# Two scaled fp16 parts instead of three bf16 parts for the inputs of a bidirectional recurrence

**Profile.** How to read it: one execution, slowest core, us unless ns; L and a number is a source line. 1 busy time by engine, 2 the same in 40 slices (tenths; PEclk the granted TensorE clock), 3 DMA queues, 4 the chain that set the end, 5 groups by cost and what they waited for, 6 DMA issues and landing times. The chain is left out here.

```text
span 3248.0 us, 126772 instructions
## 1 busy us (share of the span) xinstructions
PE 3007.5 (93%) x50228; PEld 2288.1 (70%) x50228; DVE 2528.4 (78%) x12081; ACT 1750.7 (54%) x5562; POOL 1044.8 (32%) x2518
## 2 busy tenths in 40 slices
PE   6799999999857989999999999999999998589987
PEld 2366665665513349999999999999999997255654
DVE  5699999999755658888888888888888888597772
ACT  2599999999703154444444444444444445144443
POOL 2377777777600102222222222222222222000000
PEclk9899999999968975555555555555555555689999
DMA  2323333333220000000000000000000000000000
GB/s 63 95 90 117 103 103 115 103 105 116 68 77 20 0 2 4 4 4 4 4 4 4 4 4 4 4 4 4 4 4 4 4 4 4 11 1 1 1 5 15
DMA packets 48217, 104.73 MB, mean 32 GB/s; under 512 B 11305, under 2 KB 18793, under 8 KB 47692
## 3 DMA queue, kind: packets, MB, share of 16 engines
q1 hardware_dynamic: 31756, 45.08, 4.8%
q0 software_dynamic: 13824, 50.34, 4.3%
q10 hardware_dynamic: 2112, 2.05, 0.3%
HBM read 84.06 MB, written 13.37 MB: 30 GB/s over the span
## 5 line engine op out<-in xcount | busy, mean ns | idle before, releaser
L539 PE MATMUL g_zr<-g_hp,g_wp 97*128 97x4 f16 x24576 | 1073.3, 171 | 3.3 <-DVE g_hp L589 3.3
L539 PEld LDWEIGHTS g_zr<-g_hp,g_wp 97*128 97x128 f16 x24576 | 947.9, 107 | 89.1 <-DVE g_hp L589 4.9
L640 POOL COPY s_y<-g_hs 96x8 f32<-96x8 f32 x2048 | 404.7, 198 | 1211.8 <-DVE g_hs L591 1211.8
L627 ACT ACTIVATE g_e<-g_n 96x8 f32<-96x8 f32 x2048 | 358.0, 175 | 560.6 <-DVE g_n L576 560.6
L589 DVE TENSOR_TENSOR_SCAN g_hp<-g_gates,g_e 96x16 f16<-96x16 f32 x2048 | 385.9, 188 | 272.4 <-ACT g_e L627 179.8
L517 PE MATMUL g_zr<-s_inner,g_wi 96*128 96x64 bf16 (+1 forms) x6144 | 571.2, 234 | 3.1 <-DVE g_hs L566 3.1
L624 ACT ACTIVATE g_gates<-g_zr 96x16 f32<-96x16 f32 x2048 | 401.4, 196 | 244.7 <-PE g_zr L539 244.7
L546 PE MATMUL g_n<-g_hp,g_wp 97*128 97x8 f16 x8192 | 520.2, 174 | 0.0
L892 DVE CUSTOM_DVE_ANT_0 a_negated<-a_scores,a_mask 128x1024 f32<-128x1024 f32 x384 | 468.1, 1219 | 60.4 <-PE a_scores L810 60.0
L918 ACT ACTIVATE a_probs<-a_negated,a_negmax 128x1024 f32<-128x1024 f32 x384 | 442.4, 1152 | 18.3 <-DVE a_negmax L892 8.6
L576 DVE TENSOR_TENSOR_SCAN g_n<-g_gates,g_n 96x24 f32<-96x24 f32 x2048 | 420.5, 205 | 7.8 <-ACT g_gates L624 7.8
(11 more groups left out here) (310 smaller groups left out, 3261.3 us busy)
## 6 DMA issues: line engine op xcount, KB each, us to landing
a_mask<-in_L_mask POOLq DMA_DIRECT2D x96, 512.0 KB, 5.5
a_k<-k_rows SPq DMA_DIRECT2D x96, 144.0 KB
a_q<-q_rows SPq DMA_DIRECT2D x96, 72.0 KB
o_parts<-a_o_sb SPq DMA_DIRECT2D x384, 18.0 KB
o_part<-o_parts SPq DMA_DIRECT2D x32, 192.0 KB
q_rows<-r_parts SPq DMA_DIRECT2D x12, 192.0 KB
k_rows<-r_parts SPq DMA_DIRECT2D x4, 576.0 KB, 3.6
out_x<-x SPq DMA_DIRECT2D x4, 384.0 KB, 3.0
```

The lines of the kernel that those rows point to most:

```text
L539: mm = pe.matmul(zr_bank[u, k][:, 1 - g, d, :, at], wp[0:97, part, (2 * u + d) * NG + g, :], hp[u][0:97, d * NB:(d + 1) * NB, e], start=False,
L627: act.activation(e1[u][:, :, 0], tn[u, k][:, :, 2], ACT.Tanh, scale=to_tanh).then_inc(n_and_zh[u], 1)
L640: po.tensor_copy(yv[:, 2 * u:2 * u + 2, :, token:token + 1], h.unsqueeze(3)).then_inc(y_ok[u], 1)
```

**Old kernel.**

| what | value |
|---|---|
| median time of 3 runs | 3248.55 us (3248.31 to 3249.37) |
| time of the profiled execution, its span | 3249.77 us, 3248.0 us |
| PE, PEld, DVE, ACT, POOL busy | 3007.5, 2288.1, 2528.4, 1750.7, 1044.8 us |
| matmuls on h for the gates (L539) | 24,576, 1073.3 us busy, 171 ns each |
| matmuls on h for n (L546) | 8,192, 520.2 us busy, 174 ns each |
| projections of the inputs (L517), r and z / n | 6,144 and 3,072, 571.2 and 293.1 us busy |
| granted clock in the loop | 0.50 of full speed |
| PE busy from 1800 to 2000 us | 200.00 us (5,408 matmuls) |
| first and last matmul of the loop on h | 1199.0 us, 2752.0 us |

**Task.**

```python
def _gru_dir(x, wih, whh, bih, bhh, reverse):      # x: 4 x 1024 x 192, h: 96 wide
    gx = jnp.einsum('blc,gc->blg', x, wih) + bih   # 3 gates x 96
    def step(hprev, gxt):
        gh = hprev @ whh.T + bhh
        r = jax.nn.sigmoid(gxt[:, :h] + gh[:, :h])
        z = jax.nn.sigmoid(gxt[:, h:2 * h] + gh[:, h:2 * h])
        n = jnp.tanh(gxt[:, 2 * h:] + r * gh[:, 2 * h:])
        hn = (1.0 - z) * n + z * hprev
...
def _L1_conv_ref(x, ...):
    xn = _layernorm(x, ln_g, ln_b)
    xz = jnp.einsum('bhwc,dc->bhwd', xn, w_in).reshape(B, H * W, -1)
    x_inner, z = jnp.split(xz, 2, axis=-1)
    fwd = _bigru(x_inner, ...)                     # two directions
    bwd = jnp.flip(_bigru(jnp.flip(x_inner, 1), ...), 1)   # two more
    y = jax.nn.silu(fwd + bwd) * jax.nn.silu(z)
    y = jnp.einsum('bld,cd->blc', y, w_out).reshape(B, H, W, C)
    return x + y
```

**Patch.** Inputs and weights are split into a high and a low fp16 part, and three products are formed instead of six (high x high, high x low, low x high). As fp16 has a small range, inputs and weights are scaled by powers of two: the scale of the inputs comes from a bound on them (from the layernorm's gain and offset and the input weights), and that of the weights from the largest magnitudes of all three weight tensors. Where one maximum was sought before, four are now.

```diff
-PRODUCTS = ((0, 0), (0, 1), (1, 0), (1, 1), (0, 2), (2, 0))
+PRODUCTS = ((0, 0), (0, 1), (1, 0))
+REACH = 9.85
...
-                wi=sb("wi", [C + 2, 2, 3, ND * NG, 128], BF), wp=sb("wp", [C + 1, 2, ND * NG, 128], H16),
-                unscale=sb("unscale", [C, 2]))
+                wi=sb("wi", [C + 2, 2, 2, ND * NG, 128], H16), wp=sb("wp", [C + 1, 2, ND * NG, 128], H16),
+                unscale=sb("unscale", [C, 2]), of_x=sb("of_x", [C + 2, 1], mybir.dt.int32))
...
 def down_and_gates: ScalarE
-            act.activation(magnitude, whole, ACT.Abs).then_inc(absolute, 1)
-            act.wait_ge(step, 8)
+            act.activation(gain_size[:, :], gates["gain"][:, :], ACT.Abs).then_inc(absolute, 1)
+            act.activation(offset_size[:, :], gates["offset"][:, :], ACT.Abs).then_inc(absolute, 1)
+            act.activation(w_in_size[:, :], w_in[:, 0:2 * C], ACT.Abs).then_inc(absolute, 1)
+            act.activation(magnitude[0][0:C + 1], whole, ACT.Abs).then_inc(absolute, 1)
+            act.activation(magnitude[1][:, :, :], wih[1][:, :, :], ACT.Abs).then_inc(absolute, 1)
+            act.wait_ge(magnitude_read, 1)
+            act.activation(magnitude[0][0:C], wih[0][:, :, :], ACT.Abs).then_inc(absolute, 1)
+            act.wait_ge(whh_scaled, 1)
             act.activation(wp[:, 0, :, 0:C], whole, ACT.Copy).then_inc(high, 1)
...
-            for k in range(2):
-                act.wait_ge(rest0, k + 1)
-                act.activation(wi[0:K[k], k, 1, :, 0:C], rests[k][:, :, :], ACT.Copy).then_inc(part1, 1)
...
 down_and_gates: TensorE
                     if b == 0 and k == 0:
-                        pe.wait_ge(step, 1)
-                        pe.wait_ge(ident_ok, 3)
-                        pe.matmul(in_row[:, 0:C + 1], row_max[:, :], ident[:, :], start=True,
+                        pe.wait_ge(reached, 1)
+                        for m in range(2):
+                            mm = pe.matmul(bound[:, m:m + 1], w_in_size[:, m * C:(m + 1) * C], reach[:, :],
+                                           start=(m == 0), stop=True, skip_group_check=True)
+                        mm.then_inc(bounded, 1)
+                    if b == 0 and k == 1:
+                        pe.wait_ge(reduced, 3)
+                        pe.wait_ge(magnitude_read, 1)
+                        pe.wait_ge(ident_ok, 4)
+                        pe.matmul(in_rows[:, 0:C + 2], row_max[:, :], ident[:, :], start=True,
                                   stop=True).then_inc(turned, 1)
...
+                    if b == 1 and k == 0:
+                        pe.wait_ge(picked, 2)
+                        pe.matmul(everywhere, ones[:, :], on_diagonal[:, :], start=True, stop=True).then_inc(sent, 1)
...
 project_and_split
-                    act.activation(parts(h, b)[0], product[h][:, :], ACT.Copy).then_inc(part0, 1)
-                for h in range(2):
-                    act.wait_ge(rest0, 2 * b + h + 1)
-                    act.activation(parts(h, b)[1], y[:, h, cols(b)], ACT.Copy).then_inc(part1, 1)
+                    act.activation(parts(h, b)[0], product[h][:, :], ACT.Identity, scale=by).then_inc(part0, 1)
...
-                    ve.tensor_tensor(y[:, h, cols(b)], product[h][:, :], parts(h, b)[0],
-                                     ALU.subtract).then_inc(rest0, 1)
-                for h in range(2):
-                    ve.wait_ge(part1, 2 * b + h + 1)
-                    ve.tensor_tensor(parts(h, b)[2], y[:, h, cols(b)], parts(h, b)[1], ALU.subtract)
+                    ve.scalar_tensor_tensor(parts(h, b)[1], product[h][:, :], by, parts(h, b)[0], ALU.mult,
+                                            ALU.subtract).then_inc(split, 1)
...
 gru_block: GpSimd, beside the layernorm
-                    po.memset(inner[C:C + 2, 1, 0, :, :], 1.0)
-                    po.memset(inner[C:C + 2, 1, 1:3, :, :], 0.0)
+                    po.memset(inner[C:C + 2, 1, 0, :, :], 1.0).then_inc(ones_ok, 1)
+                    po.memset(inner[C:C + 2, 1, 1, :, :], 0.0)
+                    po.wait_ge(ones_ok, 1)
+                    po.tensor_scalar(inner[C:C + 2, 1, 0, :, :], inner[C:C + 2, 1, 0, :, :], gates["of_x"][C:C + 2, 0:1].bitcast(F), None,
+                                     ALU.mult)
```

More of the change, by code:

```diff
@@ L356, in down_and_gates @@
     K = GATE_ROWS
-    wi, wp, unscale, wih, whh = (gates[n] for n in ("wi", "wp", "unscale", "wih", "whh"))
+    wi, wp, unscale, of_x, wih, whh, w_in = (gates[n] for n in ("wi", "wp", "unscale", "of_x", "wih", "whh", "w_in"))
     recycle(nc)
@@ L361, in down_and_gates @@
         sem = lambda n: c.enter_context(semaphore(nc, f"g_{n}"))
[L362 to L365, removed]
+        magnitude = [tmp(f"magnitude{k}", [C + 2, ND * NG, C]) for k in range(2)]
@@ new lines, in down_and_gates @@
+        w_in_size, gain_size, offset_size, reach = tmp("w_in_size", [C, 2 * C]), tmp("gain_size", [C, 1]), \
+            tmp("offset_size", [C, 1]), tmp("reach", [C, 1])
+        ident, ones = tmp("ident", [C + 2, C + 2]), tmp("ones", [4, C + 2])
+        row_max, largest, on_diagonal = tmp("row_max", [C + 2, 4]), tmp("largest", [4, 1]), tmp("on_diagonal", [4, 4])
+        power = tmp("power", [C + 2, 4], I32)
+        wider, divisor = tmp("wider", [C + 2, 1]), tmp("divisor", [C + 2, 1])
+        scale, negated = tmp("scale", [C + 2, 1], I32), tmp("negated", [C + 2, 1])
@@ L366, in down_and_gates @@
+        of_wih, of_wih_negated = tmp("of_wih", [C + 2, 1]), tmp("of_wih_negated", [C + 2, 1])
         ring = 3
         product = [c.enter_context(nc.psum_tensor(f"{tag}_product{k}", [C, L], F)) for k in range(ring)]
-        in_row, everywhere = (c.enter_context(nc.psum_tensor(f"g_{n}", s, F))
-                              for n, s in (("in_row", [1, BANK]), ("everywhere", [C + 2, BANK])))
+        in_rows, small = (c.enter_context(nc.psum_tensor(f"g_{n}", s, F))
+                          for n, s in (("in_rows", [4, BANK]), ("small", [C + 2, BANK])))
@@ L370, in down_and_gates @@
+        everywhere, bound = small[:, 0:4], small[0:C, 8:10]
         ready, taken = sem("down_ready"), sem("down_taken")
-        ident_ok, absolute, step, turned, sent, high = map(sem, ("ident_ok", "absolute", "step", "turned", "sent", "high"))
-        part0, rest0, part1 = map(sem, ("wi_part0", "wi_rest0", "wi_part1"))
+        ident_ok, absolute, magnitude_read, reached, bounded, reduced, turned, picked, sent, high = map(
+            sem, ("ident_ok", "absolute", "magnitude_read", "reached", "bounded", "reduced", "turned", "picked", "sent",
+                  "high"))
@@ L373, in down_and_gates @@
+        guarded, floored, widest, divided, scaled_by, whh_scaled, wih_scaled, part0 = map(
+            sem, ("guarded", "floored", "widest", "divided", "scaled_by", "whh_scaled", "wih_scaled", "wi_part0"))
         block = c.enter_context(nc.Block())
-        whole, magnitude = whh[:, :, :], rests[1][0:C + 1]
+        whole = whh[:, :, :]
         @block.gpsimd
@@ L388, in _ @@
             act.wait_ge(gates["loaded"], 16 * GATE_LOADS)
-            act.activation(magnitude, whole, ACT.Abs).then_inc(absolute, 1)
-            act.wait_ge(step, 8)
+            act.activation(gain_size[:, :], gates["gain"][:, :], ACT.Abs).then_inc(absolute, 1)
[6 more added lines that the diff above has]
+            act.wait_ge(whh_scaled, 1)
             act.activation(wp[:, 0, :, 0:C], whole, ACT.Copy).then_inc(high, 1)
             for k in range(2):
-                act.wait_ge(step, 9 + k)
+                act.wait_ge(wih_scaled, k + 1)
                 act.activation(wi[0:K[k], k, 0, :, 0:C], wih[k][:, :, :], ACT.Copy).then_inc(part0, 1)
-            for k in range(2):
-                act.wait_ge(rest0, k + 1)
-                act.activation(wi[0:K[k], k, 1, :, 0:C], rests[k][:, :, :], ACT.Copy).then_inc(part1, 1)
         @block.tensor
@@ L426, in add @@
                                         ALU.add, ALU.add).then_inc(taken, 1)
-            ve.wait_ge(absolute, 1)
-            ve.tensor_reduce(row_max[:, :], magnitude, AX.XY, ALU.max).then_inc(step, 1)
+            ve.wait_ge(absolute, 3)
+            ve.scalar_tensor_tensor(reach[:, :], gain_size[:, :], REACH, offset_size[:, :], ALU.mult,
+                                    ALU.add).then_inc(reached, 1)
+            ve.wait_ge(ident_ok, 2)
+            ve.wait_ge(absolute, 4)
+            ve.tensor_reduce(row_max[0:C + 1, 0:1], magnitude[0][0:C + 1], AX.XY, ALU.max).then_inc(magnitude_read, 1)
@@ L430, in _ @@
+            ve.wait_ge(absolute, 5)
+            ve.tensor_reduce(row_max[:, 1:2], magnitude[1][:, :, :], AX.XY, ALU.max).then_inc(reduced, 1)
+            ve.wait_ge(bounded, 1)
+            ve.tensor_reduce(row_max[0:C, 3:4], bound, AX.X, ALU.max).then_inc(reduced, 1)
+            ve.wait_ge(absolute, 6)
+            ve.wait_ge(magnitude_read, 1)
+            ve.tensor_reduce(row_max[0:C, 2:3], magnitude[0][0:C], AX.XY, ALU.max).then_inc(reduced, 1)
+            add(0)
             ve.wait_ge(turned, 1)
```

(53 more changed lines are left out.)

23 lines of the change are left out of this document (6 added, 17 removed).

**After the run.** The edit hardly moved the run time (-0.31%).

| what | before | after |
|---|---|---|
| median time | 3248.55 us (8 runs, 3248.03 to 3250.32) | 3240.27 us (8 runs, 3226.10 to 3243.72) |
| ratio of the times | | 0.9969, 95% interval 0.9955 to 0.9983 |
| profiled execution, its span | 3249.77 us, 3248.0 us | 3242.03 us, 3240.3 us |
| PE, PEld, DVE, ACT, POOL busy | 3007.5, 2288.1, 2528.4, 1750.7, 1044.8 us | 2935.7, 2137.8, 2523.0, 1736.1, 1051.5 us |
| projections of r and z, first chunk and loop | 6,144 | 3,072 |

What follows compares the result with a forecast made beforehand. The prediction took the loop's chain between engines (matmuls on h, Sigmoid, scan, Tanh, scan) as the bound, with projections in its gaps. Outside the loop, -3.5 - 0.8 + 0.4 made about -4 us: 3244.6 us, range 3240 to 3249 us.

Steps and rivals of the forecast that it cites:

- no change at the bound of 0.2%: Whole kernel: time within 0.2% of before, chance 0.76; faster by more 0.16, slower by more 0.08.
- TensorE looks full, but the projections fill gaps, so halving them gives 0 us in the loop: Recurrent loop: the chain between engines alone sets the step, 1.51 us with projections and 1.52 without, so halving gives 0 us.
- 0 us in the loop, give or take 3 us, and nothing for the rest of the kernel: Loop of 1,024 steps: 0 us, give or take 3 us; outside it, only the change's own terms were counted.
- -3.5 us for the first chunk: Ahead of the loop: 144 projections stand alone on TensorE for 7.06 us; 72 take about 3.5 us, so -3.5 us.
- -0.8 us in the tail of the split: Splitting the inputs: two ScalarE and two VectorE operations fewer per batch, but only the tail shrinks, by about 0.8 us.
- +0.4 us beside the down projection: Weight preparation beside the down projection: more Abs, reductions and small operations, four large ones fewer; +0.4 us for a later last addition.
- The feared standstill of TensorE until the maxima are there: Down projection: TensorE waits for three maxima, some 9 us more, 3254 us; chance of slower by over 0.2% was 0.08.
- GpSimd's extra multiply: Layernorm: GpSimd's extra multiply of the ones rows ends inside it; no term in the sum.

**Why the prediction was wrong, and what of it held.**

About 4 of the 8.3 us have a cause that is shown, and it is the one forecast: of the 144 matmuls on the inputs ("projections") that are issued ahead of the loop, 72 are gone, and those left took 3.66 us instead of 7.06. With the shorter tail of the split, the stretch from the down projection to the loop took 93.0 to 93.6 us in four profiles of the changed kernel and 97.3 to 97.5 us in three of the kernel before. The forecast had 3244.6 us, 4 less, called it no change at the bound of 0.2%, and the measured medians have 8.3 us less, 0.31%. For the other 4 us no cause is shown.

**TensorE looks full, but the projections fill gaps, so halving them gives 0 us in the loop.** As a mechanism this was right. A further cut from three products to one moved the loop by 0.1 us (1570.38 to 1570.24), and the recurrent layer by itself had loops of 1547.7 us before and 1548.7 after. It was read from the last chunk, whose steps of 1.52 us have no projections in them. That reading was sound for the question, though it could not show how close the edge was: with five projections behind the first half of a step instead of four, the same work took 3290.9 us. A cycle runs through both halves, from the low part of h of one half over TensorE's queue, Sigmoid and scan of the other half and back. By the steps of a kernel with six and seven projections in it (1.613 and 1.667 us), it takes 1.507 us with four, an estimate at 0.053 us for each projection, against 1.511 to 1.517 us for the step. Projections behind the second half are not in this cycle: with two behind the first half and seven behind the second, the kernel before took the same time as with four and five (ratio 1.0002 in each of two measurements).

**0 us in the loop, give or take 3 us, and nothing for the rest of the kernel.** This is the step that failed: the sum had only the terms of the change itself, took the step's length as a fixed property of the program, read from one execution, and put every other stretch at no difference. The runs showed that none of this is fixed. The unchanged kernel itself had loops of 1574.3, 1573.7 and 1571.0 us in three profiles, the changed one from 1570.3 to 1573.7 in four. Outside the loop, the last two layers, which nobody touched, took 424.3 to 431.5 us, and all that lies ahead of the down projection took 1098.0 to 1103.5 us. The first pair of profiles had the longest loop of the kernel before and the shortest of the changed one, and so showed 4.0 us in the loop that are not shown to be the change's. Steps of 1.511 to 1.517 us came with three and with six products alike (six: 1.5171, 1.5165, 1.5138, 1.5115, 1.5166, and 1.5111 and 1.5161 with two projections behind the first half and seven behind the second; three: 1.5133, 1.5166, 1.5133, 1.5135, 1.5125, 1.5133). The means are 1.5147 and 1.5138 us, 0.9 us over the loop, which such a spread doesn't tell from nothing.

**-3.5 us for the first chunk.** Measured -3.4 (7.06 to 3.66). The size hangs on the clock: most of these matmuls ran at a granted clock of 0.50, one every 0.053 us; where all of them had the full clock, 144 took 4.25 us.

**-0.8 us in the tail of the split, +0.4 us beside the down projection.** Measured -0.76 (from the input projection to the first chunk, 33.79 to 33.03) and +0.39 (from the down projection to the layernorm, 23.31 to 23.70). The feared standstill of TensorE until the maxima are there, 9 us with what follows from it, didn't come. The longest distance between two matmuls of the down projection is 0.83 us after and 0.78 before, and small matmuls for the maxima and the bound now stand between them in three places instead of two. GpSimd's extra multiply cost nothing either, the layernorm taking 33.25 and 33.18 us.

**A term that was missing.** The output projection and the preparation behind it took 43.8 to 44.0 us before and 44.7 to 44.8 after. 0.25 us of the difference lie in the preparation, in every profile, and why was not traced. The rest goes with the clock: the granted clock rose from 0.50 to full 5.2 to 6.0 us behind the first matmul of the output projection before, and 6.6 to 6.8 us behind it after. With each product of the changed kernel formed twice it rose at 4.6 us in one profile, and the stretch took 43.7 us.

**What stays open.** With everything but the recurrent layer and the feed-forward part before it left out, the change was worth 4.8 us, standard error 0.7, near the forecast. In the whole kernel it was worth 8.3 us in the first measurement, and 3.6, 6.6 and 8.1 us in the medians of three later ones. So up to 3.5 us more come in the whole kernel than the part by itself explains, and on one chip none. The spread of the times alone doesn't explain that: in the other three measurements the 95% interval of the ratio ends at 0.9983 to 0.9985, which is 4.9 to 5.5 us less. Profiles of the whole kernels, three and four in number, differ by 6.5 us in their mean spans: 4.1 us ahead of the loop, where every profile agrees, and 1.8 in the loop and 2.1 ahead of the down projection, where the values of the two kernels overlap. The last two layers were not shorter after, 429.5 us against 428.9 in the mean.

The clock has a part in it that is not settled. The shortest executions of the changed kernel in its four measurements, 3226.10, 3229.16, 3231.13 and 3229.17 us, have the highest mean granted clocks there, 0.722, 0.721, 0.721 and 0.722, where most others have 0.718 to 0.720. Over all executions the changed kernel's mean was 0.7191 and 0.7188 on the two chips where it gained 6.6 and 8.1 us, against 0.7179 for the kernel before, and 0.7196 against 0.7195 on the chip where it gained 3.6. But less work at the lower level raises the mean too, and the changed kernel with its products formed twice had 0.7198 against 0.7178 and gained only 4.4 us. That the changed kernel gets more of the full clock since its stages start at another moment relative to the clock's changes (the last two layers begin 5 to 9 us sooner) is a guess that was not tried. The Trainium skill says in "TensorE: Matmul & The Clock Gate", section "What's actually happening", that the window by which the clock is set is free-running and doesn't start anew with a kernel, so that the same kernel has differing numbers of slow matmuls; the 69.3 and 82.7 us at the lower level for the same code agree with that.

**Which variant helps.** None of those tried beats the changed kernel clearly. With one product only, which leaves out part of the precision, it was 3242.5 us against 3241.7. The kernel before with its first three bf16 products alone, which is coarser too, took 3232.2 us against 3234.7 for the changed kernel, with spreads of 11 to 12 us.

**What to carry to other kernels.**

An engine that shows 100% busy in a latency-bound loop may still be free: compare the loop's period where its extra work is present with a stretch where it is absent, and then add one unit of that work to see how far the edge is; here the first gave 0 and the second 42 us. A difference of a few microseconds between two traces is only the change's where it stands in every profile of either kernel, as the 97.3 to 97.5 against 93.0 to 93.6 us ahead of the loop do; and even then the clock's share is to be looked up, as in the 0.9 us of the output projection. A second and third profile of the unchanged kernel cost little and would have shown 3 us in the loop and 7 us in the last layers that are nobody's. Where the rest of the kernel has such a spread, cut it away and time the part.

**What the runs showed that was not expected.**

- A loop of 1,024 dependent steps has a step that differs from execution to execution by up to 5 ns with the same program (1.5115 and 1.5166 us), within 1.511 to 1.517 us for all programs that the cycle through both halves doesn't slow. In one trace of these, chunks of 16 steps agree within 0.09 us.
- 64-column matmuls with their own weights followed each other every 0.053 us in the loop at a granted clock of 0.50, and each one placed inside the critical cycle cost that much (steps of 1.561, 1.613 and 1.667 us with five, six and seven).
- The same instructions of the last two layers took 424.3 or 430.9 us by the time at the lower clock, 69.3 or 82.7 us.
